# Padding rows written as 4 KB per partition from the counts of 13 batches, and routed tiles fetched as two neighbouring rows per partition

## The chip, the core and the metric

The kernel runs on one core of one Trainium2 chip. The metric is the device time of one execution in microseconds (us); the figure for a kernel is the median of several runs. Below, PE is TensorE (the matrix engine), DVE is VectorE, ACT is ScalarE, POOL is GpSimd, and SP is SyncE, which issues most of the DMAs. PEld is TensorE's weight load.

## What is computed

The reference is one transformer block over 16 batches of 256 tokens with 128 features: an attention layer with 16 heads on the layer-normed input, added to the input, and then a mixture-of-experts layer on the layer-normed sum, added to that. Only the second layer matters here:

```python
logits = x @ Wg                                   # x: layer norm of x2, 4096 tokens x 128
probs = jax.nn.softmax(logits, axis=-1)
vals, idx = jax.lax.top_k(probs, TOP_K)           # TOP_K = 2 of E = 8 experts
weights = vals / (jnp.sum(vals, axis=-1, keepdims=True) + EPS)
cw = jnp.zeros((T, E)).at[jnp.arange(T)[:, None], idx].set(weights)
hpre = jnp.einsum('th,ehf->tef', x, W1) + b1      # F = 512
y = jnp.einsum('tef,efh->teh', jax.nn.silu(hpre), W2) + b2
out = jnp.einsum('te,teh->th', cw, y)
shared = jax.nn.silu(x @ Ws1 + bs1) @ Ws2 + bs2   # a ninth expert that sees every token
out = out + SHARED_SCALE * shared
```

## The kernel before

**Routing through a table of rows.** The kernel sends every token to its two experts only. A DRAM table, `xrows`, has one region of 4352 rows for each of the eight experts and a last dummy region of 256 rows. A row is 129 float32 values (516 B): the 128 features of a token and, in the last column, the number of the row of a second table, `orows`, to which the expert's output belongs. For each batch the kernel finds each token's two experts (DVE, lines 1008 to 1043), its place in the region of each (a matmul with a triangular matrix on PE, lines 801 to 810, and DVE, lines 1045 to 1071), and POOL scatters the 512 rows of the batch with four indirect DMAs (`scatter`, lines 448 to 463). The counts per expert grow batch by batch in `taken_sum`.

**Padding.** The experts work on tiles of 256 rows, so the last tile of a region reaches past its last token. The rows past the end must hold something harmless: zeros, and in the last column a row number (`SKIP`) that the output scatter drops as out of bounds. These padding rows are written by `pads` (lines 1265 to 1270) before all counts are known: PE counts the rows of the first `COUNTED` = 14 batches (`counts`, lines 904 to 907), DVE turns the counts into the first free row of each region (`rows_to_pad`, lines 1451 to 1455: copy `cnt`, add the region's start to `padf`, cast to `padi`), and SP writes `PADS` = (16 - 14) * 256 + 256 = 768 padding rows from there on in each of the eight regions, with one DMA a region. The rows of the later batches then overwrite the front of it. So the scatter of batch `COUNTED` waits for all eight DMAs:

```python
if isinstance(b, int) and b == COUNTED:
    pool.wait_ge(s["pads_out"], 16 * NE)
```

A padding DMA reads one row per partition (`pad_row[:, 0:1, :]`, broadcast) and writes partition `p` of block `n` to row `128 n + p`, in pieces of one row.

**The order of the work.** The attention is a software pipeline of iterations i = -2 to 19, written out by hand; every engine runs its own list of steps. In iteration i the engines work on the scores of batch i, the outputs of batch i - 1 and i - 2, the layer norm of batch i - 3 (`rows_of_tokens` on POOL, lines 417 to 439) and the routing of batch i - 4. The last iterations have no scores left, and PE fills them with the shared expert's 16 tiles of 256 tokens: tiles 0 to 6 in iteration 17, 7 to 9 in iteration 18, 10 to 12 in iteration 19, and 13 to 15 behind. POOL runs ahead of PE in one place: its iteration i copies the columns of batch i - 3 (`keep_columns`, line 446), which PE only transposes in its own iteration i + 1 (`rows_in`, line 790). In iteration 17 POOL's order is the layer norm of batch 14, the columns of batch 14, the scatter of batch 13; in iteration 18 the layer norm of batch 15, its columns, the scatter of batch 14; in iteration 19 the scatter of batch 15. The layer norm of batch b ends with writing `xrow` (lines 434 and 436), of which there are two, so line 432 waits until the scatter of batch b - 2 has landed. PE's iteration i + 4 begins with transposing `xrow` of batch i.

**The step that counts** stands before an iteration: in PE, DVE and SP the key `COUNTED + 4` (iteration 18) holds the count, `rows_to_pad` and `pads`:

```python
run(pe, iteration, {0: biases, COUNTED + 4: lambda: counts(COUNTED)})
run(dve, iteration, {0: rest_of_1, COUNTED + 4: rows_to_pad})
```

PE's matmul of the counts (line 907) waits for DVE's sum of the last counted batch (line 1071). It writes one of two PSUM banks that PE's small steps share, and the next step on that bank, which is `rows_in` (line 790), waits until DVE has copied the counts out (line 1448).

**The routed tiles.** When all rows are scattered and DVE has the list of tiles (lines 1457 to 1483), SP fetches the 39 routed tiles (`fetch`, lines 1273 to 1278) into eight buffers, up to eight tiles ahead. In a tile of 256 rows, partition p holds the rows p and p + 128. PE transposes a tile (`turn`, line 1315), runs the expert's two layers (lines 1325 to 1327 and 1336), DVE adds the bias (line 1497), and POOL scatters the 256 output rows to `orows` by the numbers in the last column (line 1559). At the end `orows` is read back in token order, weighted and added.

**The buffer `pad_row`** has 128 partitions x 2 rows and is filled at the start by two POOL memsets (lines 393 and 394). SP also writes it to the dummy region once at the start (line 317).

Of the kernel before, what the change touches and what calls it, by code (L numbers as in the profile page):

```python
# [33 lines left out]
P = 128  # L34
# [15 lines left out]
EPS_W = 1e-9  # L50
SHARED_SCALE = 0.1
TT = 256
COUNTED = 14
TQ = TT // P
NS = B * S // TT
REGION = B * S + TT
DUMMY = NE * REGION
XROWS = DUMMY + TT
XW = E + 1
PADS = (B - COUNTED) * S + TT  # L60
ROUTED_TILES = (TOPK * B * S + NE * (TT - 1)) // TT
# [53 lines left out]
def wait_apart(eng, passed, *waits):  # L115


    for sem, value in waits:
        wait(eng, sem, value)
        eng.sem_inc(passed, 1)  # L120
# [28 lines left out]
def block_kernel(nc, x, Wq, Wk, Wv, Wo, Wg, W1, b1, W2, b2, Ws1, bs1, Ws2, bs2, consts, out):  # L149
    ctx = ExitStack()  # L150
    with ctx:
        def sb(name, shape, dt=F32):
            return ctx.enter_context(nc.sbuf_tensor(name, shape, dt))

        def sem(name):
            return ctx.enter_context(nc.semaphore(name))
# [4 lines left out]
        xrows = nc.dram_tensor("xrows", [XROWS, XW], F32, kind="Internal").ap()  # L161
# [7 lines left out]
        x2nT_all = w1f[:, :, :].rearrange("p e f -> p (e f)")  # L169
        logits = sb("logits", [P, NT + 2, NE])  # L170
        top8 = sb("top8", [P, NT + 2, 8])
        pad_row = sb("pad_row", [P, TQ, XW])
        starts = sb("starts", [P, TILES + XB], I32)
        experts = sb("experts", [P, TILES + XB], I32)

# [70 lines left out]
        s = {n: sem("s_" + n) for n in names}  # L246
# [21 lines left out]
        def run(eng, iteration, before=None):  # L268

            for i in range(FIRST, 6):  # L270
                if before and i in before:
                    before[i]()
                iteration(i, i % 2)
            with eng.Fori(6, LOOPED, 2) as i:
                iteration(i, 0)
                iteration(i + 1, 1)
            for i in range(LOOPED, LAST):
                if before and i in before:
                    before[i]()
                iteration(i, i % 2)  # L280
# [9 lines left out]
        with nc.Block() as block:  # L290
            @block.sync
            def _(sp):
# [21 lines left out]
                sp.dma_start(b2r[:, 0:NE * E], b2.rearrange("(o e) h -> o (e h)", o=1)).then_inc(s["b_in"], 16)  # L314
                sp.dma_start(b2r[:, NE * E:], bs2.rearrange("(o h) -> o h", o=1)).then_inc(s["b_in"], 16)
                sp.wait_ge(s["fill_r"], 2)
                sp.dma_start(xrows[DUMMY:, :].rearrange("(q p) w -> p q w", p=P), pad_row[:, :, :]).then_inc(s["fill_out"], 16)
                sp.wait_ge(s["fill_out"], 16 * 5)

                def load_w1(n):  # L320
                    for e in range(2 * n, 2 * n + 2):
                        sp.dma_start(w1f[:, e, :], W1[e]).then_inc(s_w1_in[n], 16)
                    if n == NE // 2 - 1:
                        sp.dma_start(w1f[:, NE, :], Ws1).then_inc(s_w1_in[n], 16)
# [3 lines left out]
                def load_w2(e0, e1):  # L328
                    for e in range(e0, e1):
                        sp.dma_start(w2v[:, e, :, :], W2[e].rearrange("(f p) h -> p f h", p=P)).then_inc(s["w2_in"], 16)  # L330
# [54 lines left out]

                run(sp, iteration, {0: lambda: load_w1(0), 1: lambda: load_w1(1), 2: lambda: (load_w1(2), load_w2(0, 2)), 3: lambda: (load_w1(3), load_w2(2, 4)), 4: lambda: load_w2(4, 6), 5: lambda: load_w2(6, NE), B - 2: load_last_w2, COUNTED + 4: lambda: experts_programs["pads"](sp)})
                experts_programs["sync"](sp)

            @block.gpsimd
            def _(pool):  # L390
# [57 lines left out]
                def scatter(b, par):  # L448
# [6 lines left out]
                               (s["scat"], 16 * QT * TOPK * b))  # L455
                    if isinstance(b, int) and b == COUNTED:
                        pool.wait_ge(s["pads_out"], 16 * NE)
# [188 lines left out]
            def _(pe):  # L646
# [257 lines left out]
                def counts(n):  # L904

                    pe.wait_ge(s["tsum_r"], n + 1)
                    nc.tensor.matmul(misc("CNT", "cnt_r", 1 + n // B)[:, 0:NE], ones_b[:, :], taken_sum[:, :], start=True, stop=True).then_inc(s["cnt_ps"], 1)

                run(pe, iteration, {0: biases, COUNTED + 4: lambda: counts(COUNTED)})

# [8 lines left out]
            def _(dve):  # L919
# [283 lines left out]

                run(dve, iteration, {0: rest_of_1, COUNTED + 4: rows_to_pad})
                n = len(shared_at)
# [12 lines left out]
def experts_phase(nc, sb, sem, v):  # L1218

    xs, records, x2nT_all, logits, top8 = (v[n] for n in ("xs", "records", "x2nT_all", "logits", "top8"))  # L1220
    starts, experts, xrows, orows, out = (v[n] for n in ("starts", "experts", "xrows", "orows", "out"))
    con, ps, pad_row, a = (v[n] for n in ("con", "ps", "pad_row", "s"))
    passed, pads_out = a["passed"], a["pads_out"]
# [19 lines left out]
    xg = [left[i // 2][:, REC + i % 2 * TQ * XW:REC + (i % 2 + 1) * TQ * XW].rearrange("p (q w) -> p q w", q=TQ) for i in range(XB)]  # L1243
# [12 lines left out]
    s = {n: sem("f_" + n) for n in "xt_ps listc padc pad_i_r rec_r xhi_r xlo_r h_ps h_r y_ps y_r ysh_r wt_d wt_e wtc wt_r o_c og_w o_r".split()}  # L1256
    s_in, s_out = ([sem(f"f_{n}{j}") for j in range(XB)] for n in ("in", "out"))
# [7 lines left out]
    def pads(sp):  # L1265

        sp.wait_ge(s["pad_i_r"], 1)
        for e in range(NE):
            row = sp.value_load(padi[0:1, e:e + 1], min_val=0, max_val=XROWS - PADS)
            sp.dma_start(xrows[bass.ds(row, PADS), :].rearrange("(n p) w -> p n w", p=P), pad_row[:, 0:1, :].to_broadcast([P, PADS // P, XW])).then_inc(pads_out, 16)  # L1270

    def sync(sp):
        def fetch(r, j):


            wait_apart(sp, passed, (s_out[j], 16 * TQ * r))
            row = sp.value_load(starts[0:1, bass.ds(r * XB + j, 1)], min_val=0, max_val=XROWS - TT)
            sp.dma_start(xg[j][:, :, :], xrows[bass.ds(row, TT), :].rearrange("(q p) w -> p q w", p=P)).then_inc(s_in[j], 16)


        sp.wait_ge(list_r, 1)
        sp.wait_ge(a["scat"], 16 * QT * TOPK * B)
        for j in range(XB):
            fetch(0, j)
        with sp.Fori(1, ROUNDS - 1) as r:
            for j in range(XB):
                fetch(r, j)
        for j in range(LAST_ROUND):
            fetch(ROUNDS - 1, j)
        for j in range(XB):  # L1290
            sp.wait_ge(s_out[j], 16 * TQ * (ROUNDS if j < LAST_ROUND else ROUNDS - 1))
        ov = orows.rearrange("(p t k) e -> p t k e", p=P, k=TOPK)
        outv = out.rearrange("b (p q) e -> p b (q e)", p=P)

        def results(n):
            sp.dma_start(og[n % OG][:, :, :, :], ov[:, CH * n:CH * (n + 1), :, :]).then_inc(s_og[n % OG], 16)

        for n in range(OG):
            results(n)
        for n in range(NCH):  # L1300
            sp.wait_ge(s["o_r"], n + 1)
            sp.dma_start(outv[:, CH // QT * n:CH // QT * (n + 1), :], ob[n % OG].rearrange("p (b q) e -> p b (q e)", q=QT)).then_inc(s_fin[n % OG], 16)
            if n + OG < NCH:
                results(n + OG)
        for n in range(OG):
            sp.wait_ge(s_fin[n], 16 * NCH // OG)
# [247 lines left out]
    def gpsimd(pool):  # L1554
# [10 lines left out]
        for j in range(LAST_ROUND):  # L1565
            send(ROUNDS - 1, j)

    return {"pads": pads, "sync": sync, "tensor": tensor, "scalar": scalar, "vector": vector, "gpsimd": gpsimd}


# [20 lines left out]
```

## Time and profile before

| | us |
|---|---|
| median of 3 runs (538.21 to 540.36) | 538.38 |
| the profiled execution's own time | 536.98 |
| its span, from the first to the last instruction | 535.1 |
| mean granted TensorE clock in it, as a share of full speed | 0.957 |
| PE busy | 469.5 |
| DVE busy | 381.6 |
| ACT busy | 317.6 |
| POOL busy | 274.3 |

Times in the rows are microseconds from the start of the span. A row of a timeline gives the start, the length, the engine, the line, the operation, what it writes and reads, and in brackets how long the engine sat idle before it and what ended that. The span divides into the attention (to about 300 us), the change-over in which the last batches are routed and the shared expert runs (300 to 377 us), the routed tiles (377 to 500 us) and the read-back of the outputs (to 535 us). The change touches the change-over.

### The profile page before, as it was taken

How to read it: one execution, taken by the hardware profiler on the slowest of the kernel's cores; microseconds unless marked ns; L12 is line 12 of the kernel's file. 1: busy time of each engine (PE TensorE's matmuls, PEld its weight loads, DVE VectorE, ACT ScalarE, POOL GpSimd, SP SyncE). 2: the span in 40 equal slices, each digit the busy share in tenths (PEclk: the TensorE clock that was granted, in tenths of full speed). 3: DMA queues.
4: the chain of work that ended last, by engine and by line, in shares of the span. 5: the costliest groups of instructions: out<-in, count | busy, mean ns of one | idle time of the engine just before them, and what ended most of it. 6: DMA issues, size and time to landing. Idle time of an engine off the chain costs nothing.

```text
span 535.1 us, 14431 instructions
## 1 busy us (share of the span) xinstructions
PE 469.5 (88%) x4179; PEld 350.5 (65%) x4179; DVE 381.6 (71%) x1187; ACT 317.6 (59%) x743; POOL 274.3 (51%) x542
## 2 busy tenths in 40 slices
PE   3679898999999999999999698799999999999900
PEld 2224465666666666666665387688899999999800
DVE  5497786999898998899998345436755555555437
ACT  1327786877878778887778553333344444444534
POOL 4632222766556665566555651533166666666620
PEclk9998999999999999999999989888999999999955
DMA  7324443343222322223320001941222222222157
GB/s 229 84 83 110 136 116 97 100 124 78 77 63 78 92 70 74 69 73 93 96 58 18 17 17 31 181 68 49 57 69 75 73 71 79 74 77 72 33 194 277
DMA packets 65505, 47.25 MB, mean 88 GB/s; under 512 B 9011, under 2 KB 61019, under 8 KB 65452
## 3 DMA queue, kind: packets, MB, share of 16 engines
q1 hardware_dynamic: 60908, 38.17, 27.3%
q0 software_dynamic: 4544, 8.44, 5.0%
q8 instruction: 25, 0.41, 0.3%
q14 instruction: 28, 0.23, 0.2%
HBM read 25.24 MB, written 21.98 MB: 88 GB/s over the span
## 4 chain that ended last, share of the span: by engine, by line
PE 54%; issue 14%; POOL 13%; DVE 10%; DMA 4%; SPq 2%; ACT 1%; POOLq 1%; DVEq 0%; ACTq 0%
PE ps L1336 15%; PE ps L687 7%; PE ps L714 5%; PE ps L700 5%; POOL xrows L461 4%; PE ps L1325 4%; PE ps L1327 4%; PE ps L1326 4%; DVE negmax L1104 2%; DMA xrows<-xrow,slot 2%; POOL xrow L436 2%; PE ps L1315 2%; PE ps L758 1%; PE ps L742 1%; PE ps L759 1%
## 5 line engine op out<-in xcount | busy, mean ns | idle before, releaser
L1104 DVE TENSOR_REDUCE negmax<-ps 128x2 f32<-128x512 f32 x256 | 169.9, 682 | 16.8 <-PE ps L687 15.6
L521 ACT ACTIVATE probs<-ps 128x512 f32<-128x512 f32 x256 | 138.8, 592 | 24.1 <-PE ps L700 20.6
L687 PE MATMUL ps<-ka,qa 128*128 128x512 bf16 x256 | 94.7, 394 | 11.7 <-DVE negmax L1104 5.9
L700 PE MATMUL ps<-qa,ka 128*128 128x256 bf16 x512 | 87.9, 274 | 1.1 <-ACT probs L521 0.7
L461 POOL DMA_INDIRECT xrows<-xrow,slot x64 | 64.1, 1002 | 28.3 <-issue 22.3
L714 PE MATMUL ps<-probs,vx 128*32 128x256 f32 x1024 | 68.5, 385 | 0.0
L700 PEld LDWEIGHTS ps<-qa,ka 128*128 128x128 bf16 x512 | 48.0, 98 | 27.3 <-ACT probs L521 2.9
L1559 POOL DMA_INDIRECT orows<-vx,probs x40 | 41.9, 1048 | 41.1 <-DVE vx L1497 31.1
L687 PEld LDWEIGHTS ps<-ka,qa 128*128 128x128 bf16 x256 | 23.8, 99 | 42.7 <-DVE negmax L1104 24.8
L1559 POOL DMA_INDIRECT orows<-vx,ka x38 | 40.4, 1062 | 21.3 <-DVE vx L1497 13.9
L714 PEld LDWEIGHTS ps<-probs,vx 128*32 128x32 f32 x1024 | 26.7, 109 | 25.2 <-issue 14.1
L530 ACT ACTIVATE oT<-ps 128x256 f32<-128x256 f32 x64 | 24.3, 380 | 18.2 <-PE ps L714 17.3
L446 POOL COPY w1f<-x2nT 128x256 f32<-128x256 f32 (+1 forms) x16 | 6.4, 401 | 49.8 <-ACT x2nT L576 49.8
L414 POOL TENSOR_TENSOR xn<-xs,y 128x256 f32<-128x256 f32 (+1 forms) x16 | 9.8, 615 | 39.1 <-PE ps L751 33.3
L1388 ACT ACTIVATE fill<-ps,probs 128x256 f32<-128x256 f32 x40 | 15.7, 476 | 18.6 <-PE ps L1336 15.2
L1388 ACT ACTIVATE fill<-ps,ka 128x256 f32<-128x256 f32 x40 | 15.7, 474 | 17.7 <-PE ps L1336 17.7
L1388 ACT ACTIVATE hid<-ps,probs 128x256 f32<-128x256 f32 x40 | 15.7, 476 | 17.4 <-PE ps L1336 15.7
L1429 DVE TENSOR_TENSOR ysh<-ps,records 128x256 f32<-128x256 f32 x16 | 6.7, 422 | 24.9 <-PE ps L1336 24.9
L1388 ACT ACTIVATE hid<-ps,ka 128x256 f32<-128x256 f32 x36 | 14.1, 474 | 15.7 <-PE ps L1336 15.7
L1388 ACT ACTIVATE hid<-ps,records 128x256 f32<-128x256 f32 x32 | 12.6, 475 | 17.7 <-PE ps L1336 17.7
L1497 DVE TENSOR_TENSOR vx<-ps,probs 128x256 f32<-128x256 f32 x20 | 8.5, 425 | 20.3 <-PE ps L1336 20.3
L510 ACT ACTIVATE mT<-ps 8x512 bf16<-8x512 bf16 x32 | 18.5, 579 | 7.4 <-PE ps L734 7.4
(206 smaller groups left out, 1168.8 us busy)
## 6 DMA issues: line engine op xcount, KB each, us to landing
qa<-dq SPq DMA_DIRECT2D x32, 128.0 KB, 2.1
ka<-dk SPq DMA_DIRECT2D x128, 32.0 KB, 1.9
xrows<-pad_row SPq DMA_DIRECT2D x8, 387.0 KB, 9.3
probs<-xrows SPq DMA_DIRECT2D x20, 129.0 KB, 2.2
ka<-xrows SPq DMA_DIRECT2D x19, 129.0 KB, 2.2
dq<-qk_parts SPq DMA_DIRECT2D x16, 128.0 KB, 2.3
dk<-qk_parts SPq DMA_DIRECT2D x16, 128.0 KB, 2.4
w1f<-L_ffn_W SPq DMA_DIRECT2D x8, 256.0 KB, 3.1
```

What stands on the lines that cost most here:

```text
L461: nc.gpsimd.indirect_dma_start(out=xrows, out_offset=bass.IndirectOffsetOnAxis(ap=slot[par][:, n:n + 1], axis=0), in_=xrow[par][:, q, k, : ...
L521: nc.scalar.activation(probs[g % 2][:, 2 * (u % 2) + a, :, :].rearrange("p q t -> p (q t)"), ps_st[a], ACT.Exp).then_inc(s["exp_r"], 1)
L530: nc.scalar.activation(oT[:, g, :], ps_pv[:, 0:S], ACT.Copy).then_inc(s["ot_r"], 1)
L687: nc.tensor.matmul(ps_s1[QT * u + q][:, :, :], qa[par][:, g, q * P:(q + 1) * P], ka[par][:, g, j:j + 2, :], start=True, stop=True).then_in ...
L700: last = nc.tensor.matmul(ps_st[a][:, q * S:(q + 1) * S], ka[bp][:, g, j, q * P:(q + 1) * P], qa[bp][:, g, :], start=True, stop=True)
L714: last = nc.tensor.matmul(ps_pv[ROWS * j:ROWS * (j + 1), 0:S], vx[(par + lag) % 2][:, q, HG * g + j, :], probs[g % 2][:, j, q, :], start=q ...
L1104: nc.vector.tensor_reduce(negmax[:, q, 2 * u:2 * u + 2], ps_s1[QT * u + q], AX.X, ALU.max, negate=True).then_inc(s["max_r"], 1)
L1325: nc.tensor.matmul(ps_h[m % 2][:, f, :], high[:, at], xT[m][:, 0, :], start=True, stop=False)
L1326: nc.tensor.matmul(ps_h[m % 2][:, f, :], high[:, at], xT[m][:, 1, :], start=False, stop=False)
L1336: last = nc.tensor.matmul(ps_y[m % 2][:, q, :], hid[m % 2][:, f, q * P:(q + 1) * P], w[:, REC_W2 + f * E:REC_W2 + (f + 1) * E], start=f == ...
L1388: last = nc.scalar.activation(hid[m % 2][:, f, :], ps_h[m % 2][:, f, :], ACT.Silu, bias=w[:, REC_B1 + f:REC_B1 + f + 1])
L1559: nc.gpsimd.indirect_dma_start(out=orows, out_offset=bass.IndirectOffsetOnAxis(ap=xg[j][:, q, E:XW].bitcast(I32), axis=0), in_=yb[j][:, q, ...
```

## The change

`COUNTED` becomes 13. So the count, `rows_to_pad` and `pads` stand before iteration 17 instead of 18, `PADS` becomes (16 - 13) * 256 + 256 = 1024 rows for each region, and the scatter that waits for the padding is that of batch 13, in POOL's iteration 17. `pad_row` grows to 8 rows per partition, and a padding DMA writes 8 neighbouring rows (4128 B) from each partition. A fetched tile and the dummy region have the rows 2 p and 2 p + 1 in partition p.

```diff
-COUNTED = 14
+COUNTED = 13
...
-        pad_row = sb("pad_row", [P, TQ, XW])
+        pad_row = sb("pad_row", [P, PADS // P, XW])
...
-                sp.dma_start(xrows[DUMMY:, :].rearrange("(q p) w -> p q w", p=P), pad_row[:, :, :]).then_inc(s["fill_out"], 16)
+                sp.dma_start(xrows[DUMMY:, :].rearrange("(p q) w -> p q w", p=P), pad_row[:, 0:TQ, :]).then_inc(s["fill_out"], 16)
...
-            sp.dma_start(xrows[bass.ds(row, PADS), :].rearrange("(n p) w -> p n w", p=P), pad_row[:, 0:1, :].to_broadcast([P, PADS // P, XW])).then_inc(pads_out, 16)
+            sp.dma_start(xrows[bass.ds(row, PADS), :].rearrange("(p n) w -> p n w", p=P), pad_row[:, :, :]).then_inc(pads_out, 16)
...
-            sp.dma_start(xg[j][:, :, :], xrows[bass.ds(row, TT), :].rearrange("(q p) w -> p q w", p=P)).then_inc(s_in[j], 16)
+            sp.dma_start(xg[j][:, :, :], xrows[bass.ds(row, TT), :].rearrange("(p q) w -> p q w", p=P)).then_inc(s_in[j], 16)
```

## Rows read from the trace of the kernel before

**Rows 1.** The page: busy time of the engines, and the chain's shares.

```profile
PE 469.5 (88%) x4179; PEld 350.5 (65%) x4179; DVE 381.6 (71%) x1187; ACT 317.6 (59%) x743; POOL 274.3 (51%) x542
...
PE 54%; issue 14%; POOL 13%; DVE 10%; DMA 4%; SPq 2%; ACT 1%; POOLq 1%; DVEq 0%; ACTq 0%
```

**Rows 2.** Stretches: length, busy PE, PEld, DVE, ACT, POOL; clock, DMA share, GB/s.

```profile
307.71:329.10 21.39, 21.15 (x179) 19.31 (x180) 11.15 (x41) 10.92 (x26) 7.36 (x21) 0.92 0.03 10
...
343.20:347.20 4.00, 0.14 (x7) 0.05 (x2) 2.34 (x10) 1.57 (x4) 1.54 (x5) 0.85 1.25 176
347.20:353.60 6.40, 6.40 (x34) 5.66 (x35) 0.09 (x1) 0.47 (x2) 0.93 (x4) 0.56 0.86 115
...
362.10:373.10 11.00, 11.00 (x86) 10.44 (x87) 7.55 (x25) 3.14 (x8) 4.15 (x4) 0.84 0.16 47
...
376.70:500.00 123.30, 123.30 (x1117) 118.15 (x1118) 74.73 (x155) 58.13 (x148) 73.49 (x69) 1.00 0.25 70
```

**Rows 3.** The timeline of PE: `rows_in` and the work behind it.

```profile
303.85 0.41 PE L790 MATMUL ps<-cst,xrow 128*128 128x128 f32 x2 [1.60 <-DVE x L977]
...
307.71 0.27 PE L1325 MATMUL ps<-xT,records 128*128 128x256 bf16 x1 [1.91 <-DVE xT L1420]
...
330.69 0.41 PE L790 MATMUL ps<-cst,xrow 128*128 128x128 f32 x2 [1.42 <-DVE cnt L1448]
...
347.17 0.69 PE L790 MATMUL ps<-cst,xrow 128*128 128x128 f32 x2 [3.85 <-POOL xrow L436]
...
373.74 0.44 PE L1315 MATMUL ps<-cst,probs 128*128 128x128 f32 x2 [0.27 <-DMA probs<-xrows]
```

**Rows 4.** The timeline of POOL in the change-over.

```profile
316.36 0.19 POOL L434 CAST xrow<-cst 128x4 int32<-128x4 f32 x1 [0.26 <-POOL nmr L429]
...
332.62 1.03 POOL L461 DMA_INDIRECT xrows<-xrow,slot  x1 [0.36 <-issue]
...
336.67 0.97 POOL L461 DMA_INDIRECT xrows<-xrow,slot  x1 [0.31 <-issue]
...
343.23 0.19 POOL L429 TENSOR_SCALAR nmr<-t 128x2 f32<-128x2 f32 x1 [0.20 <-POOL t L428]
345.85 0.19 POOL L434 CAST xrow<-cst 128x4 int32<-128x4 f32 x1 [2.42 <-DMA xrows<-xrow,slot]
...
354.99 1.04 POOL L461 DMA_INDIRECT xrows<-xrow,slot  x1 [5.97 <-DMA xrows<-pad_row]
...
362.82 0.99 POOL L461 DMA_INDIRECT xrows<-xrow,slot  x1 [2.41 <-issue]
```

**Rows 5.** The timeline of SP: the padding DMAs, and the first fetches.

```profile
332.00 13.34 SPq L1270 DMA_DIRECT2D xrows<-pad_row  x8
370.18 4.03 SPq L1278 DMA_DIRECT2D probs<-xrows  x4
```

**Rows 6.** The timeline of DVE around the two places of the count.

```profile
304.40 0.10 DVE L1071 TENSOR_TENSOR taken_sum<-taken_sum,taken 128x8 bf16<-128x8 bf16 x1
...
305.31 0.17 DVE L1001 TENSOR_SCALAR t<-ve 128x2 int32<-128x2 int32 x1
...
330.39 0.16 DVE L1448 COPY cnt<-ps 128x8 f32<-128x8 f32 x1
```

**Rows 7.** More stretches, chosen for their DMA rates (columns as in rows 2).

```profile
307.00:332.00 25.00, 22.07 (x186) 19.91 (x187) 13.60 (x50) 11.78 (x29) 8.37 (x23) 0.93 0.03 12
333.00:334.00 1.00, 1.00 (x7) 0.69 (x6) 0.90 (x6) 0.00 (x0) 0.69 (x2) 0.50 1.04 282
334.00:350.00 16.00, 12.14 (x94) 10.97 (x93) 6.00 (x22) 5.09 (x13) 8.69 (x24) 0.82 1.22 183
...
527.00:530.00 3.00, 0.00 (x0) 0.00 (x0) 2.79 (x10) 1.16 (x4) 0.00 (x0) 0.50 1.06 374
```

**Rows 8.** The timeline of POOL at the start of the kernel.

```profile
2.29 0.30 POOL L393 MEMSET pad_row<- 128x256 f32 x1
...
8.41 0.65 POOL L414 TENSOR_TENSOR xn<-xs,y 128x256 f32<-128x256 f32 x1 [5.78 <-DVE nmr L945]
```

## The prediction

> **What bounds the kernel now.** I read the page first, then the timelines of the engines around the place of the count, then sums over stretches. The page shows PE busy for 88% of the span and with 54% of the chain that ended last, POOL with 13% of it [rows 1]. That average hides two stages. In the stage of the routed tiles PE is busy for all of its 123.30 us at full clock [rows 2], so nothing that a fetch does there can be worth anything unless PE waits for it. In the change-over PE is late: ahead of the transposes of batches 14 and 15 it sits idle 1.42 and 3.85 us [rows 3].
>
> The longer idle time is POOL's doing, and the padding is behind it. The eight padding DMAs go out from 332.00 on [rows 5], and POOL is released by the last of them at 354.99, after 5.97 us of idle time [rows 4]. They take 22.99 us. In that time POOL scatters batch 13: its last indirect DMA starts at 336.67, behind the padding, and the next layer norm, which needs that buffer back, stands at 345.85 after 2.42 us of waiting for the scatter to land; for the batch before, the same step waited 0.26 us for the operation ahead of it [rows 4]. That late layer norm is what PE waits for at 347.17. The wait of 5.97 us that stands in the row of the scatter of batch 14 is not the costly one: PE has shared tiles to do meanwhile.
>
> **The change part by part.**
>
> *The padding leaves this place.* The count moves to the start of iteration 17. There DVE has its last counted sum at 304.40 but comes to the count only behind line 1001, which ends at 305.48 [rows 6]. Where the count stands now, SP's first padding DMA follows the copy of the counts by 332.00 - 330.39 = 1.61 us [rows 5, 6], so the padding would start at 305.48 + 1.61 = 307.1. It is wanted when POOL comes to the scatter of batch 13, now at 332.62 [rows 4], and 333.1 with the shift worked out below. The cover is 26.0 us, and in it the DMA engines do almost nothing: 0.03 of their time between 307 and 332 [rows 7].
>
> *How long it takes is unseen,* since no padding in pieces of 4128 B is in the trace. The bytes grow by a third, 8 x 1024 x 516 B = 4.23 MB for 3.17 MB; the pieces fall from 6144 to 1024. At the rate per byte of now it is 22.99 x 4/3 = 30.65 us, the upper end. The lower end is the rate of the result's writes at the end of the kernel, 374 GB/s [rows 7]: 11.3 us. The padding itself ran at 282 GB/s in its second microsecond and at 183 GB/s over the next 16 us [rows 7]. The nearest row to long pieces from SBUF to DRAM is the result's; as the padding rows start at odd addresses I take some way off it, 15 to 20 us, which ends by 327 and is hidden. The scatter of batch 12 now shares the DMA engines with it; a delay like that of batch 13's, some 7 us more than usual, ends before 325, and PE wants that layer norm at 331.
>
> *POOL's chain without it.* From the scatter of batch 13 to PE's transpose of batch 15 the steps stay, only the wait goes: 2.42 - 0.26 = 2.16 us earlier [rows 4].
>
> *The count costs at its new place.* PE's transpose of batch 13, at 303.85 [rows 3], uses the bank of the counts and must wait until DVE has copied them. Where the count stands now it starts 330.69 - 330.39 = 0.30 us after the copy began [rows 3, 6], so it would start at 305.48 + 0.30 = 305.78, 1.93 us late. Behind it on PE stand the gates of batch 13 and the shared tiles, whose first waits for DVE, which waits for the gates, at 307.71 [rows 3]; on ACT and POOL the columns of batch 13 and the scatter of batch 12. All shift by 1.93 us. At iteration 18 the wait for the copy, 1.42 us, is gone. So PE reaches the transpose of batch 14 1.93 - 1.42 = 0.51 us late, and with it POOL's columns of batch 14 and the chain behind.
>
> *The sum.* The transpose of batch 15 moves by 0.51 - 2.16 = -1.65 us, from 347.17 to 345.5. From there to 500 us PE sets the pace, with its waits for DVE in fixed order, and everything moves along. What might be late next is the first fetch, at 370.18 [rows 5]. It follows the scatter of batch 15, which starts at 362.82 only because the scatter of batch 14 started late, at 354.99 [rows 4]; with that start some 7 us earlier, the scatter of batch 15 follows its slots, which move with PE. So the fetch moves by at least as much.
>
> *Fetches in half as many pieces* gain nothing: PE waits 0.27 us for one of the first two fetches [rows 3], and for none in the 123.30 us without idle time. The order of rows within a tile is free, since each row carries its own target; the output scatter drops as many padding rows as before.
>
> *The larger buffer* costs POOL four times 0.30 us at the start, ahead of 5.78 us of idle time that waits for DVE [rows 8], and SP's write of the dummy region stands behind seventeen other DMAs in its queue. Nothing of it shows. SP has no other step between its last maxima and the fetches, so its queue loses nothing by the move.
>
> So: 538.38 - 1.65 = 536.7 for the median; the profiled execution took 536.98, 1.4 below that median, and the same sum gives 535.3 for one like it.
>
> **The rivals.** A difference counts as measured from 0.5% on, 2.7 us.
>
> *Slower: the padding outlasts its cover.* The scatter of batch 13 then waits for it, and behind that scatter in POOL's queue stands the layer norm of batch 15, which the wait of now stands behind. The point is a length of 26.0 us. At the rate of now by bytes (and by pieces too, if the 8 rows are not joined, 8192 pieces for 6144) it is 30.65, an overrun of 4.65 us: 536.7 + 4.65 = 541.4. For it: the padding of now has never held more than 282 GB/s, and its rows start off any even address after the change too. Against it: a sixth of the pieces moves it, and 163 GB/s are enough. The Trainium skill's page "DMA: Bandwidth & Descriptors", section Specifications, speaks for this rival: it sets the least size for full rate at 512 B, so pieces of 516 B have it already, longer ones win nothing, and a third more bytes take a third longer, 541.4 in all. The row of 374 GB/s beside that of 183 speaks against it, as both are in pieces above that size.
>
> *Faster: the clock comes back.* From 347.20 to 353.60 PE runs at 0.56 of its clock, behind 4.00 us with 0.14 us of work, and from 362.10 to 373.10 at 0.84 [rows 2]. Levels of 1.2 and 2.4 GHz alternate there. With the first stretch at full clock, 6.40 x 0.44 = 2.8 us more are won: 533.9. For it: the idle time ahead shrinks by about 2 us. Against: PE may come to the end of iteration 18 sooner and idle as long.
>
> *No gain: the clock is lost earlier.* In 303.85 to 307.71 PE has little to do, and of the 21.39 us behind it 8% are lost to the clock, 1.7 us [rows 2]. The stretch of little work grows by 1.93 us. If the loss doubles, the 1.65 us are gone: 538.4.
>
> **How the numbers follow.** The forecast gets 0.46: the pieces of it are rows, and only the clock is loose. The faster rival gets 0.27, the one without gain 0.16, the slower one 0.11. Faster by over 0.5% is the faster rival and a tail of the forecast, 0.31; slower by over 0.5% is the slower rival, 0.11; within 0.5% is the rest, 0.58. The range begins at 533.2, which is the faster rival with a little of the second low stretch of the clock (11.0 x 0.16 = 1.8 us in all), and ends at 539.5, the case without gain and half the spread of the runs shown (1.1 us). The slower rival lies outside.
>
> **What would show it.** Right: eight padding DMAs that go out at about 307 and are over by 327; no wait of POOL for padding, and none for a scatter ahead of line 434 of batch 15; line 790 of batch 13 idle for longer, by some 1.9 us, and of batch 14 without the wait for the counts; line 790 of batch 15 some 1.7 us earlier, and the same distance at the first routed tile. Wrong: POOL idle at the scatter of batch 13 for the padding, or padding rows still in pieces of 516 B; PE at half its clock for much longer from 308 on; or a fetch that PE waits for.

## The result, and the profile after

The changed kernel took 537.38 us (median of 20 runs) beside 539.97 for the kernel before, timed again in the same runs: a ratio of 0.9956, 95% interval 0.9934 to 0.9977, or 2.4 us faster by that ratio. The medians are over all runs; all ratios here leave out the few executions that ran in a slower state, with a lower clock. Two more timings of the same pair, told below, gave 0.9993 (0.9962 to 1.0024) and 0.9987 (0.9957 to 1.0017), each compatible with no gain at all. Weighted by the inverse squares of their intervals the three give 0.9973 +- 0.0015, or 1.5 us. As the ratios of one kernel differ by up to 0.0047 between two timings in the table below, more than their intervals suggest, that +- is rather too narrow. The forecast was 1.65 us (536.7 us).

The first profile of the changed kernel doesn't show this gain: its span is 537.0 us, where that of the profile before was 535.1. So the parts have to be read one by one, and from a common point: DVE's line 977 of batch 14, the last step that is the same in both, at 303.28 us before and here:

```profile
304.83 0.42 DVE L977 TENSOR_TENSOR x<-ps,xs 128x256 f32<-128x256 f32 x1 [3.87 <-POOL xs L439]
...
306.82 0.16 DVE L1448 COPY cnt<-ps 128x8 f32<-128x8 f32 x1
```

The 1.55 us between the two were lost in the attention, which the change doesn't touch.

**The padding does what the change says.** The timeline of SP has the eight DMAs at 308.43 ([rows 5] at 332.00):

```profile
308.43 10.65 SPq L1270 DMA_DIRECT2D xrows<-pad_row  x8
371.62 3.87 SPq L1278 DMA_DIRECT2D probs<-xrows  x4
```

The profile's page counts 55265 packets for 65505 before. The difference of 10240 is 6144 - 1024 of the padding, 39 x 128 of the fetches and 128 of the dummy region, so rows of 516 B are joined everywhere.

```profile
DMA packets 55265, 48.30 MB, mean 90 GB/s; under 512 B 9000, under 2 KB 49747, under 8 KB 55212
```

Sums over stretches (length; busy PE, PEld, DVE, ACT, POOL; clock; DMA share; GB/s), the answer to [rows 2, 7]:

```profile
307.12:334.50 27.38, 25.00 (x201) 21.33 (x202) 12.85 (x54) 11.64 (x28) 8.96 (x25) 0.82 0.44 165
...
348.78:355.20 6.42, 6.42 (x34) 5.67 (x35) 0.08 (x1) 0.46 (x2) 4.27 (x8) 0.56 0.07 25
309.00:321.00 12.00, 9.62 (x65) 7.52 (x58) 4.87 (x22) 4.70 (x10) 8.04 (x22) 0.67 0.98 370
321.00:332.00 11.00, 11.00 (x106) 10.53 (x105) 5.49 (x17) 5.67 (x15) 0.24 (x1) 1.00 0.02 7
378.40:500.00 121.60, 121.60 (x1102) 116.51 (x1101) 73.36 (x153) 57.30 (x147) 72.39 (x68) 1.00 0.25 70
```

The DMA engines move 370 GB/s from 309 to 321 us, nearly all of it padding, and hardly anything from then on; the scatter of batch 13, the first that waits for the padding, starts at 336.51, 15 us later. The routed tiles are bound by PE as before.

**POOL's waits are gone.** Its timeline (compare [rows 4]) has line 434 of batch 14 and of batch 15 behind the operation ahead of them alone, and no wait for the padding at either scatter:

```profile
319.63 0.19 POOL L434 CAST xrow<-cst 128x4 int32<-128x4 f32 x1 [0.26 <-POOL nmr L429]
...
336.51 1.03 POOL L461 DMA_INDIRECT xrows<-xrow,slot  x1 [0.18 <-issue]
...
347.18 0.19 POOL L434 CAST xrow<-cst 128x4 int32<-128x4 f32 x1 [0.26 <-POOL nmr L429]
...
350.97 1.03 POOL L461 DMA_INDIRECT xrows<-xrow,slot  x1 [0.35 <-issue]
```

**But PE loses it at the new place of the count.** Its timeline (compare [rows 3]):

```profile
306.12 0.18 PE L907 MATMUL ps<-taken_sum,ones_b 128*128 128x8 bf16 x1 [2.33 <-DVE taken_sum L1071]
307.12 0.66 PE L790 MATMUL ps<-cst,xrow 128*128 128x128 f32 x2 [0.82 <-DVE cnt L1448]
307.71 1.94 PE L714 MATMUL ps<-probs,vx 128*32 128x256 f32 x16
...
312.51 0.37 PE L1325 MATMUL ps<-xT,records 128*128 128x256 bf16 x1 [1.91 <-DVE xT L1420]
...
334.59 0.38 PE L790 MATMUL ps<-cst,xrow 128*128 128x128 f32 x2
...
348.78 0.69 PE L790 MATMUL ps<-cst,xrow 128*128 128x128 f32 x2 [3.24 <-POOL xrow L436]
```

From line 977, the transpose of batch 13 comes at 2.29 us (0.57 before), the first shared tile at 7.68 (4.43), the transpose of batch 14 at 29.76 (27.41), and that of batch 15 at 43.95 (43.89). 1.72 us are the wait for the counts. The rest looked like the clock: line 714 takes 1.94 us for its 16 matmuls, and the stretch to the next transpose runs at 0.82. Before, the same step took 1.07 us:

```profile
304.18 1.07 PE L714 MATMUL ps<-probs,vx 128*32 128x256 f32 x16
```

So the theory after the first profile was: the long pieces gain some 2.2 us or more, the count's new place costs 2.3 us in such a run and less in a luckier one, and neither the fetch nor the early start matters.

### The profile page after: what moved, and what is told of

It is laid out like the page before. It is cut to its first block, busy times and chain, and to the rows that moved or that the text cites. A ratio compares the mean times of both kernels' runs of the same rounds, so it can differ in the third digit from the quotient of the medians.

```text
span 537.0 us, 14393 instructions
## 1 busy us (share of the span) xinstructions
PE 463.7 (86%) x4141; PEld 350.3 (65%) x4179; DVE 382.0 (71%) x1187; ACT 317.3 (59%) x743; POOL 274.0 (51%) x542
## 2 busy tenths in 40 slices
DMA packets 55265, 48.30 MB, mean 90 GB/s; under 512 B 9000, under 2 KB 49747, under 8 KB 55212
## 4 chain that ended last, share of the span: by engine, by line
PE 50%; issue 16%; POOL 13%; DVE 11%; DMA 4%; SPq 2%; ACT 1%; POOLq 1%; DVEq 0%; ACTq 0%
PE ps L1336 15%; PE ps L687 5%; PE ps L714 5%; PE ps L700 5%; POOL xrows L461 5%; PE ps L1325 4%; PE ps L1327 4%; PE ps L1326 4%; DVE negmax L1104 3%; DMA ka<-dk 2%; POOL xrow L436 2%; PE ps L1315 2%; PE ps L758 1%; PE ps L759 1%; PE ps L742 1%
## 5 line engine op out<-in xcount | busy, mean ns | idle before, releaser
L687 PE MATMUL ps<-ka,qa 128*128 128x512 bf16 x218 | 80.3, 392 | 14.4 <-DVE negmax L1104 6.9
L714 PE MATMUL ps<-probs,vx 128*32 128x256 f32 x1024 | 70.1, 392 | 0.1
L1325 PE MATMUL ps<-xT,probs 128*128 128x256 bf16 x80 | 21.8, 273 | 1.2 <-DVE xT L1420 1.2
```

Source lines behind the costliest of these rows:

```text
L687: nc.tensor.matmul(ps_s1[QT * u + q][:, :, :], qa[par][:, g, q * P:(q + 1) * P], ka[par][:, g, j:j + 2, :], start=True, stop=True).then_in ...
L714: last = nc.tensor.matmul(ps_pv[ROWS * j:ROWS * (j + 1), 0:S], vx[(par + lag) % 2][:, q, HG * g + j, :], probs[g % 2][:, j, q, :], start=q ...
L1325: nc.tensor.matmul(ps_h[m % 2][:, f, :], high[:, at], xT[m][:, 0, :], start=True, stop=False)
```

## The experiments

All times in this table are from line 977 of batch 14, in us, each row read from one profile. "Transpose" is line 790 of a batch; "chain" is from that of batch 14 to that of batch 15; "routed" is the first copy of an expert's weights on DVE (line 1489), which comes shortly before the first routed tile unless its fetch is late (e7).

| kernel | transpose 13 | transpose 14 | transpose 15 | chain | routed | ratio to before (95%) |
|---|---|---|---|---|---|---|
| before | 0.57 | 27.41 | 43.89 | 16.48 | 71.77 | 1 |
| before again (e8) | 0.58 | 28.11 | 44.73 | 16.62 | 72.61 | |
| fetch only (e3) | 0.57 | 28.10 | 46.08 | 17.98 | 73.39 | 1.0006 (0.9972 to 1.0039) |
| changed | 2.29 | 29.76 | 43.95 | 14.19 | 71.83 | 0.9956 (0.9934 to 0.9977) |
| changed again (e5) | 2.30 | 29.33 | 43.52 | 14.19 | 70.36 | 0.9993 (0.9962 to 1.0024) |
| changed, third (e11) | 2.29 | 29.51 | 43.69 | 14.18 | 68.86 | 0.9987 (0.9957 to 1.0017) |
| early count, old pieces (e1) | 2.29 | 29.77 | 45.38 | 15.61 | 72.21 | 0.9997 (0.9964 to 1.003) |
| long pieces, 14 batches (e2) | 0.58 | 28.10 | 42.68 | 14.58 | 69.49 | 0.998 (0.9951 to 1.0009) |
| the same again (e12) | 0.57 | 28.11 | 42.67 | 14.56 | 66.21 | 0.9933 (0.9908 to 0.9958) |
| changed, PE kept busy (e6) | 2.30 | 27.00 | 41.18 | 14.18 | 66.06 | 0.9953 (0.9916 to 0.9989) |
| changed, count beside (e4) | 0.57 | 25.76 | 39.94 | 14.18 | 64.85 | 0.9918 (0.9884 to 0.9952) |
| the same again (e10) | 0.57 | 26.56 | 40.75 | 14.19 | 67.52 | 0.9895 (0.9854 to 0.9936) |
| before, count beside (e7) | 0.57 | 26.01 | 40.41 | 14.40 | 65.60 | 1.0068 (1.0035 to 1.0102) |
| long pieces, 14, beside (e9) | 0.57 | 25.56 | 40.00 | 14.44 | 64.99 | 0.992 (0.9887 to 0.9952) |

Up to the transpose of batch 15, a step repeats from profile to profile within 0.8 us wherever no small-piece padding is in it. The last column but one moves by up to 3.3 us in the same kernel, by low stretches of the clock behind that transpose: in e2 the clock was 0.73 from 348.83 to 355.20 us and 0.84 from 362.60 to 373.60, in e12 it was 1.00 in the same work.

**e1: the early count with the old pieces.** The kernel before with one line changed:

```diff
-COUNTED = 14
+COUNTED = 13
```

Expected: 

> The kernel before with the counts of 13 batches alone: the padding goes out before iteration 17 as in the changed kernel, but in pieces of one row (8192 of 516 B), and the fetch is the old one. My theory: the long pieces are what makes the early padding fit its cover of some 26 us. At the rate of before (22.99 us for 6144 pieces) it takes 30.65 us, POOL waits for it some 4.7 us at the scatter of batch 13, the layer norm of batch 15 stands behind that wait, and the kernel is 3 us slower than before: ratio about 1.0055. Rival: the early place alone is the gain (the padding is quicker when no scatter runs beside it), no wait of POOL, and the ratio is that of the changed kernel, 0.9956.

Measured: the padding starts at 307.95 us and holds POOL until 337.56, 29.6 us for 8192 pieces (30.65 expected), and both waits are there, though the second is short:

```profile
323.87 0.19 POOL L434 CAST xrow<-cst 128x4 int32<-128x4 f32 x1 [4.62 <-DMA xrows<-xrow,slot]
...
337.56 1.04 POOL L461 DMA_INDIRECT xrows<-xrow,slot  x1 [1.70 <-DMA xrows<-pad_row]
```

Its stretch from 309 to 336 us ran at this rate:

```profile
309.00:336.00 27.00, 23.84 (x198) 21.50 (x195) 14.13 (x55) 12.72 (x32) 9.60 (x25) 0.87 1.13 167
```

So the rate does belong to the small pieces, not to what ran beside the padding: 167 GB/s where the long ones made 370. The padding did outlast its cover, as in my theory, but by 1.70 us in place of 4.7. Of the 3 us between, 1.7 are POOL, which came to the scatter at 335.86, that much later from line 977 than forecast; the other 1.3 are a padding 1.05 us shorter than expected, and an earlier start. The 0.5% loss didn't come; neither did the rival's gain.

**e2 and e12: the long pieces alone.** The kernel before with

```diff
-        pad_row = sb("pad_row", [P, TQ, XW])
+        pad_row = sb("pad_row", [P, PADS // P, XW])
...
-            sp.dma_start(xrows[bass.ds(row, PADS), :].rearrange("(n p) w -> p n w", p=P), pad_row[:, 0:1, :].to_broadcast([P, PADS // P, XW])).then_inc(pads_out, 16)
+            sp.dma_start(xrows[bass.ds(row, PADS), :].rearrange("(p n) w -> p n w", p=P), pad_row[:, :, :]).then_inc(pads_out, 16)
```

and the dummy region in neighbouring rows, as in the change.

Expected of e2: 

> The kernel before with the long pieces alone: counts of 14 batches, 6 neighbouring rows (3096 B) from each partition, the old fetch. My theory: what cost time before was the scatter of batch 13 stuck in the padding. At the rate of the changed kernel (4.23 MB from 308.4 to about 322.5 us, 300 GB/s) 3.17 MB take 10.6 us from 332.0, so the scatter of batch 13 lands at 343 to 344 and line 434 of batch 15 waits 0.3 to 0.8 us in place of 2.42: a gain of 1.6 to 2.1 us without the count's delay in iteration 17, ratio 0.996 to 0.997. Rival: only the earlier place takes the padding off the path, and this kernel gains nothing: ratio 1.000, and 2.4 us of waiting stay.

Expected of e12: 

> The long pieces alone a second time (counts of 14 batches, old fetch), next to the changed kernel. My theory: as fast as the changed kernel or a little faster, since the chain from line 790 of batch 14 to that of batch 15 is as short (14.2 to 14.6 us for 16.5 to 18.0 before) and line 790 of batch 14 comes 1 to 2 us earlier: line 790 of batch 15 at 42.0 to 43.0, ratio 0.994 to 0.998. Rival: the early count is half of the gain, and this kernel stands nearer to 1.000 than the changed kernel.

The timelines of PE and POOL in e2:

```profile
334.25 0.41 PE L790 MATMUL ps<-cst,xrow 128*128 128x128 f32 x2 [1.41 <-DVE cnt L1448]
348.83 0.44 PE L790 MATMUL ps<-cst,xrow 128*128 128x128 f32 x2 [1.96 <-POOL xrow L436]
```
```profile
347.24 0.19 POOL L434 CAST xrow<-cst 128x4 int32<-128x4 f32 x1 [0.26 <-POOL nmr L429]
```

Without moving the count at all, line 434 waits no longer, and the chain falls to 14.6 us, where it was 16.5 to 18.0. The stall at the count, 1.41 us, stays where it was. Line 790 of batch 15 comes 1.0 us earlier than the mean of the changed kernel's three profiles (43.72). The ratios, 0.998 and 0.9933, point the same way against 0.9956, 0.9993 and 0.9987 without settling which of the two kernels is faster. By the transposes the early count is no part of the gain, and e12, timed beside the changed kernel (e11), stands further from 1 than that does (0.9933 for 0.9987): the rival of e12 falls.

**e3: the fetch alone.** The kernel before with the last line of the change's diff, and the dummy region likewise.

Expected: 

> The kernel before with the fetch (and the dummy region) in neighbouring rows alone. My theory: nothing but up to 0.3 us at the first two tiles, since PE is busy without a gap in the routed tiles: ratio 0.9995 to 1.000, and the stretch from the first line 1489 to the end of the span stays at 160.1 us. Rival: the fetch in half as many pieces is where the changed kernel's 0.4% come from, the routed stage is some 2 us shorter: ratio 0.996.

Measured: ratio 1.0006, whose interval leaves room for 0.3%, and from the first line 1489 to the end of the span 160.1 us as before. The profile has the same waits as before, with other numbers, among them:

```profile
350.06 0.19 POOL L434 CAST xrow<-cst 128x4 int32<-128x4 f32 x1 [3.91 <-DMA xrows<-xrow,slot]
```

Since its padding is that of the kernel before, this is a second measurement of the wait of 2.42 us in [rows 4]: it can be 3.91. Hence the next run.

**e8: the kernel before again.**

Expected: 

> The kernel before once more, for a second profile. My theory: the wait of line 434 of batch 15 for the landed scatter, 2.42 us in the first profile, is a matter of how the scatter mixes with 6144 small pieces and varies (it was 3.91 us in the kernel with only the fetch changed, whose padding is the same): 2 to 4 us, and line 790 of batch 15 at 43.9 to 46.1 us from line 977 of batch 14. Rival: 2.42 us is what it always is, and line 790 of batch 15 is at 43.9 +- 0.3.

```profile
346.37 0.19 POOL L434 CAST xrow<-cst 128x4 int32<-128x4 f32 x1 [2.57 <-DMA xrows<-xrow,slot]
```

2.42, 2.57 and 3.91 us in three profiles: it varies, and the value that the forecast used was the lowest.

**e4 and e10: the count beside the work.** The changed kernel with the count moved from the start of iteration 17 to where PE waits for DVE's inputs of the first shared tile anyway, and DVE's part behind those inputs:

```diff
                     if has(i, 4):
                         gates(i - 4)
+                    if isinstance(i, int) and i == COUNTED + 4:
+                        counts(COUNTED)
...
-                run(pe, iteration, {0: biases, COUNTED + 4: lambda: counts(COUNTED)})
+                run(pe, iteration, {0: biases})
...
                     for n in shared_here(i, 1):
                         shared(n)
+                    if isinstance(i, int) and i == COUNTED + 4:
+                        rows_to_pad()
...
-                run(dve, iteration, {0: rest_of_1, COUNTED + 4: rows_to_pad})
+                run(dve, iteration, {0: rest_of_1})
```

Expected of e4: 

> The changed kernel with the count moved from the start of iteration 17 into it: PE counts behind the gates of batch 13, where it waits for DVE anyway, and DVE turns the counts into rows behind the first three shared tiles' inputs. So line 790 of batch 13 no longer waits for line 1448. My theory: the count's delay of 1.7 us and the low clock that follows it eat most of what the padding's move wins. Without them the transpose of batch 14 is 1.6 us earlier than before (329.1 where it was 330.69), the layer norm of batch 15 another 2.16: line 790 of batch 15 some 3.7 us earlier than before from line 977 of batch 14 on (40.2 us for 43.89), ratio 0.992 to 0.994. Rival: the delay is hidden in idle time that comes anyway, and the ratio is that of the changed kernel, 0.9956.

Expected of e10: 

> The changed kernel with the count beside, once more, next to the changed kernel itself. My theory: 3.5 us at line 790 of batch 15 are its due against the changed kernel and the same shared tiles follow, so the ratio to the kernel before is 0.990 to 0.994 and its median lies 2.5 to 4.5 us below the changed kernel's in this call. Rival: the first profile was lucky with the clock (no low stretch at all behind 355 us), and the median lies less than 2 us below it.

The timeline of PE in e4 (its lines lie two lower from 977 on):

```profile
305.49 0.41 PE L790 MATMUL ps<-cst,xrow 128*128 128x128 f32 x2 [1.60 <-DVE x L979]
...
330.68 0.38 PE L790 MATMUL ps<-cst,xrow 128*128 128x128 f32 x2
...
344.86 0.69 PE L790 MATMUL ps<-cst,xrow 128*128 128x128 f32 x2 [3.24 <-POOL xrow L436]
```

The transpose of batch 13 waits for line 977's step as before the change, no transpose waits for the counts, and that of batch 15 is at 39.94 us, 4.0 earlier than in the changed kernel (40.2 was expected). Ratios of 0.9918 and 0.9895: a version that beats both kernels. Timed beside each other in e10 and e11, its median is 534.48 for the changed kernel's 538.85, 4.4 us less.

**e5 and e11: the changed kernel again.**

Expected of e5: 

> The changed kernel once more, unchanged, for a second profile. Times count from DVE's line 977 of batch 14, the last step that is the same in all kernels. The first profile of the changed kernel has line 790 of batch 15 at 43.95 us for 43.89 before, no gain, with the clock low from line 790 of batch 13 on; the timed runs say 2.4 us. My theory: what a single execution gains hangs on where the low stretches of the clock fall, and the profile was an unlucky one. Here line 790 of batch 15 lies between 41.8 (no more low clock than before) and 44.0, the wait of POOL for padding and for the landed scatter is zero again, and the ratio is 0.994 to 0.998. Rival: the changed kernel always loses the clock there, line 790 of batch 15 is at 43.9 to 44.0 again, and the timed gain comes from somewhere else.

Expected of e11: 

> The changed kernel a third time, for its ratio and its clock next to the others of this call. My theory: line 790 of batch 14 at 29.3 to 29.8 us from line 977 behind 7 to 10 us of low clock, line 790 of batch 15 at 43.5 to 44.0, line 1489 at 70.3 to 71.9; ratio 0.995 to 0.999. Rival: as the ratios of 0.9956 and 0.9993 differ, the gain is not there at all: 1.000.

The stretch from the transpose of batch 13 to that of batch 14 in e5:

```profile
306.72:333.70 26.98, 23.57 (x201) 20.60 (x202) 13.13 (x54) 11.62 (x28) 9.47 (x25) 0.87 0.45 168
```

The clock is 0.87 there and was 0.82 in the first profile; the transpose of batch 14 is 0.43 us earlier, not the 2 us that I thought possible. In all three profiles the transpose of batch 14 is 1.2 us or more behind every profile with the count in its old place, and that of batch 15 stays at 43.5 to 44.0, so on this point the rival of e5 was the better one. In e11 line 1489 came at 68.86 us, earlier than the 70.3 to 71.9 expected; the ratio was as expected, but its interval holds the rival's 1.000 too. What gains against the kernel before is the other side: its own transpose of batch 15 lies at 43.89 to 46.08.

**e6: PE kept busy around the count.** The changed kernel with 48 matmuls more, of no use, in PE's idle time:

```diff
+                def busy(n):
+                    for _ in range(n):
+                        nc.tensor.matmul(ps[:, 7, 0:P], ident_b[:, :], tri_b[:, :], start=True, stop=True)
+
                 def counts(n):
+                    if n == COUNTED:
+                        pe.wait_ge(s["max_r"], UNITS * QT * B)
+                        busy(22)
...
                     first(i, par, 0, 0)
+                    if isinstance(i, int) and i == COUNTED + 4:
+                        busy(8)
...
                         gates(i - 4)
+                    if isinstance(i, int) and i == COUNTED + 4:
+                        busy(18)
```

Expected: 

> The changed kernel with 48 matmuls more on PE, of no use, into a PSUM bank that nothing reads: 22 ahead of the count, 8 behind it, 18 behind the gates of batch 13, in places where PE waits for DVE. My theory: the 2.4 us that line 790 of batch 14 came later than forecast are the clock, lost because PE has so little to do around the count. With PE at work there the clock stays at its upper level, line 790 of batch 14 comes 27.3 to 28.0 us from line 977 for 29.76, and line 790 of batch 15 about 41.5 to 42.2 for 43.95: ratio 0.992 to 0.995. Rival: the fall of the clock is not tied to PE's work there, or the delay is in DVE's chain: line 790 of batch 14 stays at 29.5 or later, ratio 0.996 or above.

The same stretch in e6, and its two transposes with line 714 and the first shared tile (now line 1335) between them:

```profile
307.54:332.20 24.66, 22.43 (x219) 20.34 (x220) 13.09 (x54) 11.62 (x28) 9.53 (x25) 1.00 0.49 184
```
```profile
307.54 0.41 PE L790 MATMUL ps<-cst,xrow 128*128 128x128 f32 x2 [0.36 <-DVE cnt L1458]
307.88 1.07 PE L714 MATMUL ps<-probs,vx 128*32 128x256 f32 x16
...
311.40 0.27 PE L1335 MATMUL ps<-xT,records 128*128 128x256 bf16 x1 [0.89 <-DVE xT L1430]
...
332.24 0.38 PE L790 MATMUL ps<-cst,xrow 128*128 128x128 f32 x2
```

The transpose of batch 13 is as late as in the changed kernel (2.30 us), so the wait is still there; the clock is 1.00 throughout, and the transpose of batch 14 is at 27.00 us, 2.3 to 2.8 earlier than in the changed kernel. Line 714 takes 1.07 us again, and the first shared tile comes at 6.16 us from line 977, 1.73 later than before: the wait for the counts and nothing else. So the low clock between the two transposes cost 2.3 to 2.8 us. Not all of that belongs to the count's new place: with the count in iteration 18 the clock of this stretch was 0.94 in the first profile and 0.88 in e8, e3, e2 and e12, with the early count 0.81 to 0.87. The ratio, 0.9953, is just short of the 0.992 to 0.995 expected; e5, timed beside it, has 0.9993.

**e7: the kernel before with the count beside.** The diff of e4 on the kernel before, so in iteration 18.

Expected: 

> The kernel before (counts of 14 batches, padding in pieces of one row, old fetch) with the count moved into iteration 18 as in the kernel with the count beside: behind the gates of batch 14, and on DVE behind the shared tile of that step. My theory: the count's place is worth its stall alone, 1.42 to 1.58 us: line 790 of batch 14 no longer waits for line 1448 and comes 25.8 to 26.5 us from line 977 for 27.41, line 790 of batch 15 moves by as much, or by a little less or more as the padding now starts some 2 us behind the scatter of batch 13 and that scatter is less stuck in it: ratio 0.995 to 0.998. Rival: the idle time is taken up again at line 790 of batch 15, which waits for the same padding, and the ratio is 1.000.

The transpose of batch 14 comes at 26.01 us, 1.4 earlier, as expected. That of batch 15, at 40.41, is 3.5 earlier, more than expected: the padding now starts at 339.40 us, behind the scatter of batch 13, which is no longer stuck. But the kernel is 0.7% slower, where a gain was expected. POOL, SP and PE:

```profile
360.43 1.03 POOL L461 DMA_INDIRECT xrows<-xrow,slot  x1 [13.19 <-DMA xrows<-pad_row]
```
```profile
339.40 11.88 SPq L1274 DMA_DIRECT2D xrows<-pad_row  x8
374.73 4.03 SPq L1282 DMA_DIRECT2D probs<-xrows  x4
```
```profile
377.08 0.66 PE L1319 MATMUL ps<-cst,probs 128*128 128x128 f32 x2 [8.04 <-DMA probs<-xrows]
```

A padding that ends at 360 holds the scatters of batch 14 and 15, and the first fetch is late: PE has run out of shared tiles and waits 8.04 us for it. Before, that wait was 0.27 us [rows 3]. The padding's end has a second user, and there it had hardly any slack.

**e9: long pieces, counts of 14 batches, the count beside.** e2 and e7 together.

Expected: 

> Counts of 14 batches, the padding in long pieces (6 rows, 3096 B), the count inside iteration 18 as in the run that put it there with the old pieces, the old fetch. My theory: the early count buys nothing that the long pieces don't; it only brings the count to a place where its wait costs more. With long pieces the padding starts at about 34 us from line 977 of batch 14 and is over some 12 us later, POOL's scatter of batch 14 waits for it 4 to 6 us and the scatter of batch 15 is on time again: line 790 of batch 15 at 40.0 to 40.5 us, line 1489 at 65 to 68, ratio 0.991 to 0.995, like the changed kernel with the count beside. Rival: only the early count takes the padding off the way of the last scatters; here the first fetch is late as it was with the old pieces (374.7 us), and the ratio is 1.000 or above.

```profile
337.74 8.48 SPq L1274 DMA_DIRECT2D xrows<-pad_row  x8
365.50 4.05 SPq L1282 DMA_DIRECT2D probs<-xrows  x4
```
```profile
349.53 1.03 POOL L461 DMA_INDIRECT xrows<-xrow,slot  x1 [3.76 <-DMA xrows<-pad_row]
```

POOL waits 3.76 us for the padding and it costs nothing: the fetch goes out at 365.50, and the ratio is 0.992, that of the changed kernel with the count beside. So with long pieces neither the counts of 13 batches nor the fetch of neighbouring rows is needed, as far as these intervals can tell.

## Why the prediction came out as it did

*The place of the gain* was read rightly: POOL's wait at line 434 of batch 15, not the longer one for the padding. The table's chain column shows it; every kernel without small-piece padding beside or ahead of the scatter of batch 13 has 14.2 to 14.6 us. In e1, where that scatter itself waits 1.70 us for the padding, it is 15.61.

*Its size* was too small. The term was 2.16 us from one profile; the mean chain of three profiles with the old padding is 17.03 us for 14.19, 2.84 us.

*The count at its new place* is the step that failed. Forecast: all shifts by 1.93 us and gives back 1.42, so the transpose of batch 14 is 0.51 us late. The wait came at 1.72 us, as read. But the three profiles have that transpose at 29.53 us in the mean, for 27.87 before: 1.66 late. The wait explains 1.72 - 1.42 = 0.30 us of this; the clock took the other 1.4, and e6 shows that it was the clock. This was the rival without gain, at 0.16: its mechanism happened in all three profiles, at 1.2 us beyond the forecast in the mean. The two errors, 0.68 too little gain and 1.15 too little cost, nearly cancel: -1.18 us at the transpose of batch 15 for a forecast of -1.65, and 0.06 us later in the first pair of profiles. That the total came out near is luck.

*The last step*, that everything behind moves along and the first fetch with it, is not shown: line 1489 lies at 68.86 to 71.83 us in the changed kernel and at 71.77 to 73.39 with the old padding, a spread by the clock as large as the gain. And in the third profile (e11) PE waits for the first two fetches, a sign that the forecast had named for being wrong:

```profile
375.29 0.41 PE L1315 MATMUL ps<-cst,probs 128*128 128x128 f32 x2 [0.74 <-DMA probs<-xrows]
376.32 0.44 PE L1315 MATMUL ps<-cst,probs 128*128 128x128 f32 x2 [0.62 <-DMA probs<-xrows]
```

The same two waits stand in the profiles of e4, e6, e9 and e12, at 0.45 to 0.89 us each. Where PE is through with the shared tiles early enough, the first fetch becomes the next limit.

*The padding's length* was put at 15 to 20 us for fear of the odd row addresses; it was 12 at 370 GB/s, next to the lower end, so the row addresses, multiples of 516 B, did not keep long pieces far below the 374 GB/s of the result's writes. The delay of 7 us for the scatter of batch 12 didn't come either (0.26 us at 319.63); with small pieces it did (4.62 us in e1).

*The slower rival* had its mechanism right, as e1 shows, for pieces that stay small. That 516 B already have the full rate, the rule of the Trainium skill's page "DMA: Bandwidth & Descriptors", section Specifications, doesn't fit these runs: 167 GB/s for pieces of 516 B, 370 for 4128 B. Whether the length alone does it is open: long pieces also give each partition a stretch of its own, where single rows of neighbouring partitions interleave, and no run separates the two.

*The faster rival*, a full clock behind the transpose of batch 15, didn't come in the first profile (0.56 again from 348.78 on) but in part in the others (0.73 and 0.74 in e5 and e11), by no rule that these runs show. *The fetch and the start-up memset* cost and gave nothing that shows, as forecast (e3; the memset took 0.94 us).

## What to carry to other kernels

A wait that is caused by a bulk transfer need not carry the transfer's name: here the small scatter stuck in the padding cost more than the wait for the padding itself. Before moving a bulk transfer to an earlier place, make it shorter where it is; the move put the count, which needs a round trip from DVE over PE and back, into a stretch where PE has little to do, and here the idle matrix engine paid twice, by the wait and by the clock behind it. A short step with a round trip belongs into a wait that is there anyway; but see what it releases, since in e7 it let the padding start later and the first fetch with it.

## What the runs showed of the hardware that was not expected

Executions of one program differ by more than the whole effect of this change, and the clock goes with it: among the 20 runs of the changed kernel one with a mean granted clock of 0.967 had a span of 531.3 us, and one with 0.951 a span of 540.2. The mean clock is not all of it, as at 0.960 the spans run from 532.0 to 537.3. Within a profile this is seen at the same place: the work behind the transpose of batch 15 up to line 1489 took 27.88 us in the first profile of the changed kernel and 25.17 in the third, with the same instructions. A single profile could have proved the change useless; intervals from a common instruction, over several profiles, gave the parts.

A stream of 516 B pieces slowed the other DMAs far more than a stream of 4128 B pieces with twice its rate did. Four scatter DMAs issued into the first kept POOL idle for 4.62 us at line 434 (e1); into the second they cost no wait that shows (0.26 us in the changed kernel, as in the kernel before, where no padding ran beside them). In e7, where the small pieces start only behind the scatter of batch 13, the next line 434 waits 0.26 us as well.
